# A four-layer graph network on one core: two bias products become constant tiles added on VectorE, one product works from rounded parts, and the order of steps is laid out anew

### Which function is being tuned?

```python
# layer 0 (A*A, three linear maps)
h = relu(A2 @ (x @ W1)); h = relu(A2 @ (h @ W2)); y = A2 @ (h @ W3)          # A2 = adj * adj
# layer 1 (two graph convolutions with biases, then LSTMs over windows of 1 to 4 nodes)
h = relu(einsum('ts,bsh->bth', adj, x @ Wg0 + bg0))
h = relu(einsum('ts,bsh->bth', adj, h @ Wg1 + bg1))
for p in range(1, 5): h[:, last node of each window of p] = lstm_last(window)
# layer 2 (graph attention with softmax)
# layer 3 (normalised adjacency, W1, batchnorm, relu, W2, batchnorm)
```

### What was edited?

The bias of gh and that of gx are no longer products in every half. At set-up, TensorE makes two constant tiles once: floor0, minus the first bias carried through adj, and shift1, what both biases add after the second convolution. In gh, `max(product, floor0)` on VectorE takes the place of a bias product and ScalarE's relu; the part of the bias that this leaves out is held in shift1, through adj and Wg1. In gx, VectorE adds shift1 to the bank in place, and after it ScalarE's relu and VectorE's low part follow as before. z is kept as two rounded parts (the high one by ScalarE, the low one by VectorE), and oz multiplies parts of A2 with them in three passes, where it was one fp32 product. ORDER has the same 101 entries in another sequence. The eight small transfers that built the bias rows are gone.

```diff
 ORDER = [
-    ("stats2", 0), ("ax", 0), ("gates", 0), ("ax", 1), ("hout", 0), ("tanhc", 0), ("stats2", 1), ("h1", 0),
-    ("gates", 1), ("norm2", 0), ("rest", 0), ("tanhc", 1), ("hout", 1), ("s1", 0), ("h1", 1), ("ah1", 0),
-    ("norm2", 1), ("x2T", 0), ("rest", 1), ("gates", 2), ("tanhc", 2), ("wh", 0), ("s1", 1), ("h2a", 0),
-    ("hout", 2), ("s2", 0), ("inputs", 3), ("gates", 3), ("tanhc", 3), ("lrelu", 0), ("hout", 3), ("h2b", 0),
-    ("x2T", 1), ("rowmax", 0), ("ah1", 1), ("rest", 3), ("gates", 4), ("s2", 1), ("tanhc", 4), ("hout", 4),
-    ("z", 0), ("expo", 0), ("wh", 1), ("lrelu", 1), ("rowmax", 1), ("inputs", 5), ("gates", 5), ("pT", 0),
-    ("tanhc", 5), ("hout", 5), ("expo", 1), ("h2a", 1), ("att", 0), ("inputs", 6), ("stats3", 0), ("gates", 6),
-    ("pT", 1), ("tanhc", 6), ("hout", 6), ("h2b", 1), ("rest", 6), ("att", 1), ("oz", 0), ("gates", 7),
-    ("stats1", 0), ("stats3", 1), ("tanhc", 7), ("hout", 7), ("z", 1), ("norm1", 0), ("norm3", 0), ("inputs", 8),
-    ("gates", 8), ("oz", 1), ("hout", 8), ("norm3", 1), ("stats1", 1), ("tanhc", 8), ("agg", 0), ("gax", 0),
-    ("inputs", 9), ("gates", 9), ("agg", 1), ("gh", 0), ("norm1", 1), ("hout", 9), ("tanhc", 9), ("stat", 0),
-    ("inputs", 10), ("gax", 1), ("gates", 10), ("gh", 1), ("tanhc", 10), ("hout", 10), ("stat", 1), ("gah", 0),
-    ("gah", 1), ("backT", 0), ("backT", 1), ("gx", 0), ("gx", 1),
+    ("ax", 0), ("gates", 0), ("ax", 1), ("hout", 0), ("tanhc", 0), ("h1", 0), ("gates", 1), ("tanhc", 1),
+    ("rest", 0), ("hout", 1), ("rest", 1), ("h1", 1), ("stats2", 0), ("ah1", 0), ("stats2", 1), ("gates", 2),
+    ("norm2", 0), ("tanhc", 2), ("hout", 2), ("h2a", 0), ("inputs", 3), ("s1", 0), ("norm2", 1), ("x2T", 0),
+    ("gates", 3), ("wh", 0), ("s2", 0), ("hout", 3), ("lrelu", 0), ("tanhc", 3), ("x2T", 1), ("rest", 3),
+    ("rowmax", 0), ("h2b", 0), ("gates", 4), ("ah1", 1), ("s1", 1), ("tanhc", 4), ("hout", 4), ("expo", 0),
+    ("s2", 1), ("z", 0), ("lrelu", 1), ("inputs", 5), ("gates", 5), ("pT", 0), ("rowmax", 1), ("hout", 5),
+    ("tanhc", 5), ("h2a", 1), ("att", 0), ("stats3", 0), ("expo", 1), ("oz", 0), ("stats1", 0), ("inputs", 6),
+    ("gates", 6), ("wh", 1), ("tanhc", 6), ("pT", 1), ("hout", 6), ("norm1", 0), ("h2b", 1), ("att", 1),
+    ("rest", 6), ("stats3", 1), ("gates", 7), ("norm3", 0), ("tanhc", 7), ("hout", 7), ("z", 1), ("inputs", 8),
+    ("norm3", 1), ("gates", 8), ("oz", 1), ("tanhc", 8), ("hout", 8), ("gax", 0), ("inputs", 9), ("stats1", 1),
+    ("gh", 0), ("gates", 9), ("norm1", 1), ("gah", 0), ("hout", 9), ("agg", 0), ("tanhc", 9), ("inputs", 10),
+    ("gax", 1), ("gx", 0), ("agg", 1), ("gates", 10), ("gh", 1), ("hout", 10), ("tanhc", 10), ("stat", 0),
+    ("gah", 1), ("backT", 0), ("stat", 1), ("gx", 1), ("backT", 1),
...
-SCALAR_MOVES = {("h1", 0), ("h1", 1), ("z", 0), ("gax", 0), ("gh", 0), ("x2T", 0),
+SCALAR_MOVES = {("h1", 0), ("h1", 1), ("gax", 0), ("x2T", 0),
                 ("h2a", 1), ("h2b", 0), ("h2b", 1), ("wh", 0), ("pT", 0)}
 VECTOR_MOVES = {("h2a", 0)}
-SETUP_STEPS = 11
-MEMSETS = 6
+SETUP_STEPS = 12
+MEMSETS = 4
...
+        A2_parts = sb("A2_parts", [128, 2, N], fp32r)
...
-        rs4 = sb("rs4", [128, 1, N], fp32r)
-        bg4 = sb("bg4", [128, 2, D], fp32r)
+        floor0 = sb("floor0", [128, 1, D])
+        shift1 = sb("shift1", [128, 1, N])
...
-            z, z_r = twins("z", [128, 2, BH, D], fused)
+            z_r = fr("z_r", [128, 2, BH, D])
...
-            sp.wait_ge(setup_dve, SETUP_STEPS)
-            sp.wait_ge(setup_pool, MEMSETS)
-            for k in range(4):
-                sp.dma_start(rs4[k:k + 1, 0, :].bitcast(fp32), rs_hl[:, k // 2, :].bitcast(fp32))\
-                  .then_inc(rows_built, 16)
...
+                mm(G[:, 0, N:N + 1], AT[:], ones[:, 0:1], start=True, stop=True).then_inc(setup_pe, 1)
...
+            def bias_rows():
+
+                pe.wait_ge(setup_dve, SETUP_STEPS - 2)
+                pe.wait_ge(loaded_second, 16 * len(SECOND_LOADS))
+                mm(G[0:1, 0, 2 * D:3 * D], rs_col, AT[:], start=True, stop=True)
+                mm(G[0:1, 0, 3 * D:4 * D], bg0_col, wg1_raw, start=True, stop=True).then_inc(setup_pe, 1)
+
+            def bias_tiles():
+
+                pe.wait_ge(setup_dve, SETUP_STEPS - 1)
+                mm(G[:, 1, D:2 * D], rs, bg[:, 0, :], start=True, stop=True)
+                mm(G[:, 2, D:2 * D], wgb, ars, start=True, stop=False)
+                mm(G[:, 2, D:2 * D], bg[:, 1, :], rs, start=False, stop=True).then_inc(setup_pe, 1)
...
                 if step == "oz":
                     pe.wait_ge(ready["z"], n + 1)
-                    mm(per_batch(fill(step, h, t)), A2T[:], z[:, h], start=True, stop=True)\
-                        .then_inc(full(step, h), 1)
+                    o = per_batch(fill(step, h, t))
+                    for a, d in PASSES:
+                        i = mm(o, A2_parts[:, a, :], gah_parts(h)[d], start=(a == d), stop=(a, d) == PASSES[-1])
+                    i.then_inc(full(step, h), 1)
...
                 if step == "gh":
                     pe.wait_ge(ready["gyT"], n + 1)
                     o = per_batch(fill(step, h, t))
-                    if isinstance(t, int) and t == 0:
-                        pe.wait_ge(rows_built, 16 * 4 * 2)
-                    mm(o, rs4[:, 0, :], bg4[:, 0:1, :].to_broadcast([128, BH, D]), start=True, stop=False,
-                       skip_group_check=True)
                     for b in range(BH):
-                        i = mm(o[:, b, :], yT[:, h, b, :], wg0[:], start=False, stop=(b == BH - 1),
-                               skip_group_check=True)
+                        i = mm(o[:, b, :], yT[:, h, b, :], wg0[:], start=True, stop=True)
                     i.then_inc(full(step, h), 1)
                 if step == "gah":
                     pe.wait_ge(ready["gh1"], n + 1)
...
                     pe.wait_ge(ready["gy2T"], n + 1)
                     o = per_batch(fill(step, h, t))
-                    mm(o, bg4[:, 1, :], rs4[:].to_broadcast([128, BH, N]), start=True, stop=False)
                     if isinstance(t, int) and t == 0:
                         pe.wait_ge(split_lo, 3)
                     for a, d in PASSES:
-                        i = mm(o, wg1[:, a, :], gah_parts(h)[d], start=False, stop=(a, d) == PASSES[-1])
+                        i = mm(o, wg1[:, a, :], gah_parts(h)[d], start=(a == d), stop=(a, d) == PASSES[-1])
                     i.then_inc(full(step, h), 1)
...
+                if step == "z":
+                    take(step, h, t, gah_parts(h)[HI], "z_hi")
                 if step == "gah":
                     take(step, h, t, gah_parts(h)[HI], "gy2T_hi")
...
-                    take(step, h, t, xl[:, HI, BH * h:BH * h + BH, :], "xl_hi", ACT.Relu)
+                    act.wait_ge(ready["gx_shifted"], n + 1)
+                    act.activation(xl[:, HI, BH * h:BH * h + BH, :], per_batch(bank_of(step, h)), ACT.Relu)\
+                        .then_inc(ready["xl_hi"], 1)
...
+            V.tensor_copy(A2_parts[:, HI, :], A2T[:]).then_inc(a2_hi, 1)
+            dve.wait_ge(a2_hi, 1)
+            V.tensor_tensor(A2_parts[:, LO, :], A2T[:], A2_parts[:, HI, :].bitcast(fp32), ALU.subtract)
...
-                if step in ("gah", "agg"):
-                    name = "gy2T" if step == "gah" else "agg"
-                    hi, lo = gah_parts(h) if step == "gah" else agg_parts(h, n)
+                if step in ("z", "gah", "agg"):
+                    name = {"z": "z", "gah": "gy2T", "agg": "agg"}[step]
+                    hi, lo = agg_parts(h, n) if step == "agg" else gah_parts(h)
                     dve.wait_ge(ready[name + "_hi"], n + 1)
                     V.tensor_tensor(lo, per_batch(bank_of(step, h)), hi.bitcast(fp32), ALU.subtract)\
                         .then_inc(ready[name], 1)
+                if step == "gh":
+                    wait_filled(dve, step, h, t)
+                    V.tensor_tensor(h1[:, h, :, 0:D], per_batch(bank_of(step, h)),
+                                    floor0[:].to_broadcast([128, BH, D]), ALU.max).then_inc(ready["gh1"], 1)
                 if step == "gx":
+                    o = per_batch(bank_of(step, h))
+                    wait_filled(dve, step, h, t)
+                    V.tensor_tensor(o, o, shift1[:].to_broadcast([128, BH, N]), ALU.add)\
+                        .then_inc(ready["gx_shifted"], 1)
...
+                        dve.wait_ge(setup_pe, 5)
+                        V.tensor_copy(ars, G[0:1, 0, 2 * D:3 * D])
+                        chain(V.tensor_copy(wgb, G[0:1, 0, 3 * D:4 * D]))
...
+                        dve.wait_ge(setup_pe, 6)
+                        V.tensor_scalar(floor0[:, 0, :], G[:, 1, D:2 * D], -1.0, None, ALU.mult)
+                        chain(V.tensor_copy(shift1[:, 0, :], G[:, 2, D:2 * D]))
```

(41 more changed lines are left out.)

### Where does the old version spend its time?

How to read it: one execution, slowest core, us unless ns; L and a number is a source line. 1 busy time by engine, 2 the same in 40 slices (tenths; PEclk the granted TensorE clock), 3 DMA queues, 4 the chain that set the end, 5 groups by cost and what they waited for, 6 DMA issues and landing times.

```text
span 1436.4 us, 28238 instructions
## 1 busy us (share of the span) xinstructions
PE 1380.1 (96%) x8824; PEld 1214.9 (85%) x8824; DVE 1130.6 (79%) x3539; ACT 965.6 (67%) x2013; POOL 283.4 (20%) x477
## 2 busy tenths in 40 slices
PE   7899999999999999999999999999999998867987
PEld 6798999999898989899999989898989997754465
DVE  4558787878888787878787888878787878886777
ACT  4566676666757676767666675767676765646878
POOL 0111211212121212121121212121212112200067
PEclk9999999999999999999999999999999999988999
DMA  3000010101010100001010101010000100054424
GB/s 113 16 8 8 8 38 2 44 0 44 0 44 0 37 7 29 15 7 37 0 43 0 44 0 44 0 36 8 29 15 7 37 0 29 1 206 149 160 93 154
DMA packets 29801, 54.30 MB, mean 38 GB/s; under 512 B 3386, under 2 KB 4676, under 8 KB 29636
## 3 DMA queue, kind: packets, MB, share of 16 engines
q1 hardware_dynamic: 29764, 53.84, 10.8%
HBM read 28.66 MB, written 25.17 MB: 37 GB/s over the span
## 4 chain that ended last, share of the span: by engine, by line
PE 87%; DVE 8%; ACT 2%; issue 1%; POOL 0%; SPq 0%; DMA 0%; DVEq 0%; POOLq 0%; ACTq 0%
PE G L789 31%; PE F L679 12%; PE F L690 8%; PE F L864 4%; PE F L780 3%; PE F L750 2%; PE F L773 2%; PE F L667 2%; PE F L700 2%; PE F L717 2%; PE F L694 2%; PE F L710 2%; PE F L767 2%; PE F L648 2%; DVE x L1118 2%; PE F L726 1%
## 5 line engine op out<-in xcount | busy, mean ns | idle before, releaser
L941 ACT ACTIVATE G<-G,gbias 128x512 f32<-128x512 f32 (+2 forms) x448 | 240.1, 536 | 149.5 <-PE G L789 147.2
L789 PE MATMUL G<-XW,wih 128*128 128x256 f32 (+2 forms) x1584 | 299.4, 327 | 5.7 <-DVE XW L1247 3.1
L789 PEld LDWEIGHTS G<-XW,wih 128*128 128x128 f32 x1584 | 240.5, 189 | 32.0 <-DVE XW L1247 8.5
L789 PE MATMUL G<-hs,whh 128*128 128x256 f32 (+2 forms) x1152 | 203.5, 311 | 0.3 <-DVE hs L1252 0.2
L679 PE MATMUL F<-y2T,w 128*128 128x512 f32 x768 | 190.2, 397 | 3.0 <-DVE y2T L1130 3.0
L789 PEld LDWEIGHTS G<-hs,whh 128*128 128x128 f32 x1152 | 171.8, 188 | 8.7 <-DVE hs L1252 0.4
L574 POOL TENSOR_TENSOR XW<-H,XW 128x256 fp32r<-128x256 f32 (+1 forms) x112 | 95.7, 877 | 383.3 <-ACT XW L949 383.3
L679 PEld LDWEIGHTS F<-y2T,w 128*128 128x128 f32 x768 | 140.9, 188 | 31.7 <-DVE wg L1082 2.6
L555 POOL TENSOR_TENSOR lnve<-lnmv,eps 128x4 f32<-128x4 f32 x96 | 19.1, 199 | 611.4 <-DVE lnmv L1112 611.4
L954 ACT ACTIVATE tanhc<-cell 128x512 f32<-128x512 f32 (+2 forms) x176 | 90.0, 511 | 54.7 <-DVE cell L1230 26.6
L1118 DVE TENSOR_SCALAR x<-x,lnmv,lnr 128x128 f32<-128x128 f32 x384 | 120.3, 380 | 3.7 <-POOL lnr L557 3.7
(11 more groups left out here) (181 smaller groups left out, 2803.4 us busy)
## 6 DMA issues: line engine op xcount, KB each, us to landing
xin<-in_x SPq DMA_DIRECT2D x32, 256.0 KB, 2.7
x_dram<-x SPq DMA_DIRECT2D x32, 256.0 KB, 2.0
hpre_dram<-E SPq DMA_DIRECT2D x32, 256.0 KB, 2.0
X<-hpre_dram SPq DMA_DIRECT2D x8, 1024.0 KB, 9.2
X<-x_dram SPq DMA_DIRECT2D x8, 1024.0 KB, 5.5
out_rows<-fin SPq DMA_DIRECT2D x32, 256.0 KB, 2.0
AGG<-in_l_wihT SPq DMA_DIRECT2D x1, 1024.0 KB, 7.2
AGG<-in_l_whhT SPq DMA_DIRECT2D x1, 768.0 KB, 7.8
```

What stands on the lines that cost most here:

```text
L789: i = mm(o, weights[:, a, g * D:(g + 1) * D], data[d], start=first and (a, d) == PASSES[0], stop=last and (a, d) == PASSES[-1], skip_group ...
L941: act.activation(gact[:, 0:width] if g == GATE_G else G[:, g, 0:width], G[:, g, 0:width], ACT.Tanh, bias=gbias[:, p - 1, g:g + 1], scale=1 ...
```

### How long did it take before?

| | before |
|---|---|
| median of 3 runs | 1444.24 us (1443.07 to 1444.35) |
| the profiled execution | 1438.16 us, span 1436.4 us |
| PE busy | 1380.1 us (96%), 8824 matmuls |
| PE weight load busy | 1214.9 us (85%) |
| DVE busy | 1130.6 us (79%) |
| ACT busy | 965.6 us (67%) |
| POOL busy | 283.4 us (20%) |
| mean granted clock | 0.986 |

### What was predicted before the run?

TensorE was taken to bound the kernel. Shorter bias and oz work was to save 0.67 us per half, 21 us over 32 halves, less about 3 us for new waits: 1426 us, range 1415 to 1440 us.

### What happened to the run time?

The edit cost 3.8% of the run time.

The change makes the kernel slower. The median is 1497.65 us (1496.24 to 1501.9, 4 runs), beside 1444.3 us before in the same comparison; the ratio is 1.0376, with a 95% interval of 1.0353 to 1.0399.

A forecast was written before the change was run, and what follows sets the result against it.

The forecast's parts named there:

- the sum: Steady middle: two bias products about 0.54 us, oz about 0.13 us; 0.67 us per half, 21 us over 32 halves.
- nearly all that leaves TensorE's queue leaves the time: Steady middle: TensorE is busy for all but about 0.1 of 85 us, so 1.34 us of a 78 us body goes.
- Most of this is covered: gx and z chains, each one operation longer: the new order has first-half gh, gah and gx earlier, hiding most of it.
- the order may give or take a few us: Start and drain, where TensorE waits 8.3 us for normalised x: the new order may shift the time a few us either way.
- given back in all for new waits: Whole kernel: about 3 us of the saving deducted for new waits.
- The strongest way to the other side: VectorE delivers cell states or gx parts late: 0.9 us per half unit, 29 us over 32, ending at 1452 us; slower chance 0.08.
- the share that the prediction had put down: VectorE's load per body: three new operations per half raise it from 63.7 to about 68 us of 76.5 us, 88%.

### Why was the prediction wrong?

It had said 1426 us, 1415 to 1440 us, with a chance of 0.87 of faster. The kernel took 1497.65 us, where it had taken 1444.3.

**The main cause was in no term of the sum: VectorE fetches its loop's code anew at each turn.** The change gives VectorE six more operations per body (195 recorded in one body, now 201) and more ahead of the loop: in the built program, waits and register steps included, 273 instructions in the loop for 268, and 418 ahead of it for 395. My reading is that the loop then reaches into one more piece of the code; no record shows the pieces themselves. What the trace shows is this: each turn brings five instruction packets of 8 KB where there were none, VectorE stands for 2.8 us between its last operation and its next, TensorE waits out 2.7 us of it, and in nine of eleven turns TensorE's granted clock then falls for a short while, 1.6 us of a body more. Bodies take 81.2 us on average, and 77.0 us without the refetch.

Two runs show the cause. With nothing but 64 already met waits put ahead of VectorE's loop, so that it lies elsewhere in the code, the changed kernel took 1454.5 us, with no packets in the loop, bodies of 77.0 us, and 0.2 us from the loop's branch to VectorE's next record where the changed kernel had 3.1 to 3.4. With nothing but 39 instructions of the same kind put into VectorE's queue of the kernel before (23 ahead of the loop, 16 in it), that kernel took 1514.7 us beside 1441.7, with packets at each turn and 2.7 to 2.9 us from the branch to the next record. The waits alone do not make this loss: the 16 in the loop take 1.6 us of a body, and bodies grew by 5.3 and 6.3 us in turn.

The price, from the spans of the changed kernel with and without the 64 waits: eleven bodies of 81.23 against 77.03 us are 46 us, and 3.4 us more from the last body's start on, some 50 us of the 58.1 us by which the span grew. By the medians it is 43 us, or 51 with the 8.2 us that the 64 waits cost added, of a loss of 53. The same pair shows that the length of the loop alone does not decide: with 273 instructions it was refetched where 418 stood ahead of it, and not where 482 did.

The Trainium skill, page "Runtime: NRT & Kernel Launch", section "Instruction fetch mechanics", says that an engine's instruction memory holds 512 instructions for most engines and is filled ahead in order, and that a taken branch to code outside the window it holds "forces a DMA fetch of the target page before execution can continue". The traces agree on the branch and the fetch, and show its price: VectorE stands for 2.8 us in the changed kernel, and for about 2.9 us in the kernel before with its loop shifted. The page names blocks of 16 KiB; the packets here are of 8 KB. A loop of 273 instructions, well under 512, was refetched: what counts is the loop's length together with where it starts.

**That nearly all that leaves TensorE's queue leaves the time** held for the engine's rate and not for the result. The forecast took 1.34 us per body out of TensorE's queue. With the old products in the new order, bodies took 78.17 us, and with the new products 77.03: 1.14 us. The new order itself costs 0.3 us (77.85 to 78.17) through a wait of about 0.4 us for the low part of the product of A2 with h1, so 0.8 us is left, 13 us over 16 bodies and not 21.

**"Most of this is covered" by the new order**, said of the longer chains of gx and z, was right in the loop. With the new products in the old order, and the same 64 waits ahead of VectorE's loop, the kernel took 1486.6 us: TensorE waited 1.3 us a body for x, and bodies took 79.9 us.

**Start and drain, where "the order may give or take a few us" and 3 us were given back in all for new waits,** came out too small, and is the second step that failed. They cost 14.8 and 7.8 us in the trace, 3.4 us of the latter being the last refetch. With the order alone exchanged, the first two bodies were 5.6 us and the end 7.1 us longer; with the products alone, the first two bodies were 10.5 us longer. TensorE's waits in the first 130 us show where:

```profile
PE F L703 <- DVE h_parts L1146: 4.0, 1, 4.0
PE F L721 <- DVE h L1150: 2.6, 2, 1.8
```

The first row is z's new low part, which stands in VectorE's queue behind the splitting of the weights (39.66 to 44.3 us); before, ScalarE alone moved z and TensorE waited 0.7 us. The second is the maximum of gh. The granted clock in 45 to 60 us is 0.66, where it was 1.00. That the splitting is what delays z was read from the trace and not tried.

**The strongest way to the other side** named VectorE, "near full and in order". VectorE was the engine that came late, yet its load was not why. With the 64 waits ahead of the loop, the same operations ran at 77.0 us a body, VectorE was busy 795.5 of 900 us there (88%, the share that the prediction had put down), and TensorE 894.7 of them. And 39 instructions that only wait were enough to bring the pause into the kernel before.

Without the refetch the change would still not have paid. The changed kernel with the 64 waits has a span of 1452.1 us; taking their 8.2 us from it leaves 1443.9 us, 7.5 us over the 1436.4 us of before: 13.8 us lost in the first two bodies and 4.4 us at the end, against 0.8 us gained in each of 13 bodies. By the medians of that comparison (1454.5 and 1441.7 us) it would be 4.6 us over. Both are worked out and were not run.

### What carries over to other kernels?

Where an engine's loop is long, as VectorE's of 273 instructions here, adding a few instructions to it or ahead of it can change whether its code is fetched again at each turn. In a profile, look at the packets of the instruction queues over the loop and for idle time put down to "issue" in front of the loop's first operation, and shift the loop by some harmless instructions to see whether it goes. A saving per iteration also has to be set against fill and drain, where products that got a longer chain can wait in full, as the one for z's low part did here (4.0 us).

### What did the runs show of the hardware?

- With five instruction packets of 8 KB a turn VectorE stood for 2.8 us in one kernel and for about 2.9 us (of a pause of 4.2, the rest being added waits) in another. From the branch to VectorE's next record it was 3.1 to 3.4 and 2.7 to 2.9 us, and 0.2 to 0.3 us in the four kernels without packets in the loop. The data moved is 40 KB of the 1.79 MB of a body; the engine's wait at the branch is the cost.
- A pause of 2.7 us of TensorE was followed by a lower granted clock (0.57 over 4 us where it was read) in nine of eleven turns, and by none in two: bodies of 81.5 and of 79.9 us with the same operations.
- Waits that were met long before stand 0.10 us apart on VectorE. Sixty-four of them took 6.6 us and cost the body that they stood ahead of 8.2 us: 5.5 us of TensorE waiting, the rest of it the lower clock that followed.
